# Folding the attention gate into v, and reordering VectorE's work ahead of the first expert tile

### Which function is being tuned?

```
mod = (silu(c) @ wmod).reshape(4, 6, 1, 128)      # sa, ca, ga, sb, cb, gb for each batch
ga, gb = sign(.) * max(abs(.), 0.25)              # 0 counts as positive
h = layernorm(x) * (1 + ca) + sa                  # x: 4 x 512 x 128, float32
q, k, v = h @ Wq + bq, h @ Wk + bk, h @ Wv + bv
s = causal(q @ k.T / sqrt(128)); e = exp(s - max over the whole batch)
x = x + ga * ((e / sum(e over the whole batch)) @ v)
h = layernorm(x) * (1 + cb) + sb
# top 2 of 8 experts by h @ gate_w + gate_b, softmax of the two
# expert: z = (h @ w1 + b1) * (h @ w2 + b2); y = silu(z @ wg + bg) @ w3 + b3
x = x + gb * (sum of the two experts' y by weight)
```

### What was edited?

The gate now multiplies `v` when it is taken from PSUM, and the sum with x is one operation that reads PSUM, the reciprocal and x. The bias of `v` is put into PSUM by TensorE, as one product of three rows of bf16 parts that GpSimd cuts from it; the first batch's `v` uses bank 7, the others bank 3. For the second layer norm the guess of the reciprocal root lies in PSUM (the last columns of bank 3), and the Newton steps are ordered anew around it. `v` is taken ahead of the logits and the top two. The first tile's sum and product come before the last batch's positions; the four parts of the table of tiles follow tiles 2, 3, 4 and 6 instead of 0, 1, 2 and 4. The wait for the bias load, the two loads of the gates and the waits of TensorE are set to match.

```diff
+        rs2 = psum[:, 3, T - 2 * NB:T].rearrange("p (a n) -> p a n", a=2)
-        TABLE_AT = (0, 1, 2, 4)
+        TABLE_AT = (2, 3, 4, 6)
...
+            pool.wait_ge(bv_loaded, 16)
+            for n in range(2):
+                done(nc.gpsimd.tensor_copy(bv_parts[:], bv3[:]))
+                done(nc.gpsimd.tensor_scalar(bv_cut[:], bv_parts[:], past[0:3, n:n + 1], None, ALU.mult))
+                done(nc.gpsimd.tensor_tensor(bv3[:], bv3[:], bv_cut[:], ALU.subtract))
+            nc.gpsimd.tensor_copy(bv_parts[:], bv3[:]).then_inc(bv_ready, 1)
...
+            def refine2_begin(b):
...
+                vec.scalar_tensor_tensor(out=even, in0=mv[:, 1, rows, 1], scalar=EPS, in1=guess,
+                                         op0=ALU.add, op1=ALU.mult).then_inc(newton2_step, 1)
+                vec.scalar_tensor_tensor(out=shift, in0=mv[:, 1, rows, 0], scalar=-1.0, in1=guess,
+                                         op0=ALU.mult, op1=ALU.mult).then_inc(shift_ready, 1)
+                dve.wait_ge(newton2_step, 2 * b + 1)
+                vec.scalar_tensor_tensor(out=odd, in0=even, scalar=-0.5, in1=guess, op0=ALU.mult, op1=ALU.mult) \
+                    .then_inc(newton2_step, 1)
...
+                vec.scalar_tensor_tensor(out=rstd[:, 1, rows], in0=odd, scalar=1.5, in1=guess,
+                                         op0=ALU.add, op1=ALU.mult).then_inc(norm2_ready, 1)
+                vec.scalar_tensor_tensor(out=nmr[:, 1, rows], in0=odd, scalar=1.5, in1=shift,
+                                         op0=ALU.add, op1=ALU.mult).then_inc(norm2_ready, 1)
...
-                vec.tensor_tensor(v[:, b % 2], psum[:, 3].rearrange("p (j d) -> p j d", j=J),
-                                  bv_bc[:].unsqueeze(1).to_broadcast([P, J, P]), ALU.add).then_inc(v_ready, 1)
+                vec.tensor_tensor(v[:, b % 2], psum[:, v_in(b)].rearrange("p (j d) -> p j d", j=J),
+                                  over_j(ga, b), ALU.mult).then_inc(v_ready, 1)
...
-                    vec.scalar_tensor_tensor(out=att[:], in0=psum[:, 7].rearrange("p (j d) -> p j d", j=J),
-                                             scalar=rinv[:, 0:1], in1=over_j(ga, b), op0=ALU.mult, op1=ALU.mult) \
-                        .then_inc(att_ready, 1)
-                    dve.wait_ge(att_ready, b + 1)
-                    vec.tensor_tensor(x[:, b], att[:], x[:, b], ALU.add).then_inc(x1_ready, 1)
+                    mine = x[:, b]
+                    vec.scalar_tensor_tensor(out=mine, in0=psum[:, 7].rearrange("p (j d) -> p j d", j=J),
+                                             scalar=rinv[:, 0:1], in1=mine, op0=ALU.mult, op1=ALU.add) \
+                        .then_inc(x1_ready, 1)
...
                 if b == B + 1:
+                    expert.load(0)
                     xt_rest(0)
                     xt_rest(1)
+                    first_sum(0)
+                    expert.load(1)
+                    first_product(0)
                 if b >= B:
                     positions(b - 2)
                     probs(b - 2)
...
+                mm(acc, ones_bf[0:3, :], bv_parts[:].unsqueeze(1).to_broadcast([3, J, P]), start=True, stop=False,
+                   skip_group_check=True)
                 for j in range(J):
-                    ins = mm(psum[:, 3, j * P:j * P + P], ht[:, j * P:j * P + P], wv[:], start=True, stop=True)
+                    ins = mm(acc[:, j * P:j * P + P], ht[:, j * P:j * P + P], wv[:], start=False, stop=(j == J - 1),
+                             skip_group_check=True)
```

More of the change, by code:

```diff
@@ L90, in adaln_block @@
         bqk = sb("bqk", [P, 2])
-        bv_bc = sb("bv_bc", [P, P])
+        bv3 = sb("bv3", [3, P])
+        bv_cut = sb("bv_cut", [3, P])
+        bv_parts = sb("bv_parts", [3, P], BF16)
+        past = sb("past", [P, 2])
         gate_w = sb("gate_w", [P, E])
@@ L114, in adaln_block @@
         ln_v = sb("ln_v", [P, 2, NB])
-        rs0 = sb("rs0", [P, 2, NB])
+        rs0 = sb("rs0", [P, NB])
         newton_a = sb("newton_a", [P, 2, NB])
@@ L130, in adaln_block @@
         rinv = sb("rinv", [P, 1])
-        att = sb("att", [P, J, P])
         rows = sb("rows", [P, 2, J, K2, RW])
@@ L212, in adaln_block @@
         mod_ready = sem("mod_ready")
-        gates_loaded = sem("gates_loaded")
+        ga_loaded = sem("ga_loaded")
+        gb_loaded = sem("gb_loaded")
+        bv_loaded = sem("bv_loaded")
+        bv_ready = sem("bv_ready")
         w_hi_ready = sem("w_hi_ready")
@@ L236, in adaln_block @@
         rinv_ready = sem("rinv_ready")
-        att_ready = sem("att_ready")
         x1_ready = sem("x1_ready")
@@ L240, in adaln_block @@
         rs2_ready = sem("rs2_ready")
+        newton2_step = sem("newton2_step")
+        shift_ready = sem("shift_ready")
         norm2_ready = sem("norm2_ready")
@@ L301, in turned2_in, with v_in @@
             return (7, 7, 1, 2)[b]
+        def v_in(b):
+            return 7 if b == 0 else 3
         def weights(n):
@@ L331, in _ @@
                     sp.dma_start(bqk[:, n:n + 1], col(w)).then_inc(small_loaded, 16)
-            sp.dma_start(bv_bc[:], row(bv_in).to_broadcast([P, D])).then_inc(small_loaded, 16)
+            sp.dma_start(bv3[:], row(bv_in).to_broadcast([3, D])).then_inc(bv_loaded, 16)
             sp.dma_start(gate_w[:], gate_w_in).then_inc(small_loaded, 16)
@@ L343, in _ @@
             sp.wait_ge(gates_stored, 16)
-            for n, g in enumerate((ga, gb)):
-                sp.dma_start(g[:], gate_rows[:, n].unsqueeze(0).to_broadcast([P, B, D])).then_inc(gates_loaded, 16)
+            sp.dma_start(ga[:], gate_rows[:, 0].unsqueeze(0).to_broadcast([P, B, D])).then_inc(ga_loaded, 16)
+            sp.dma_start(gb[:], gate_rows[:, 1].unsqueeze(0).to_broadcast([P, B, D])).then_inc(gb_loaded, 16)
             w3_v = w3_in.rearrange("e (c p) d -> p c e d", c=FC)
@@ L447, in _ @@
             nc.gpsimd.memset(pad[:, AT_TO:AT_TO + 1].bitcast(I32), 1 << 20).then_inc(pad_ready, 1)
+            for n in range(2):
+                done(nc.gpsimd.tensor_scalar(past[:, n:n + 1], part_f[:], float(n + 1), None, ALU.is_ge))
+            pool.wait_ge(bv_loaded, 16)
+            for n in range(2):
+                done(nc.gpsimd.tensor_copy(bv_parts[:], bv3[:]))
+                done(nc.gpsimd.tensor_scalar(bv_cut[:], bv_parts[:], past[0:3, n:n + 1], None, ALU.mult))
+                done(nc.gpsimd.tensor_tensor(bv3[:], bv3[:], bv_cut[:], ALU.subtract))
+            nc.gpsimd.tensor_copy(bv_parts[:], bv3[:]).then_inc(bv_ready, 1)
             def weights_lo(n):
@@ L464, in refine1 @@
                 rows = slice(first * J, last * J)
-                mv1, guess = mv[:, 0, rows], rs0[:, 0, rows]
+                mv1, guess = mv[:, 0, rows], rs0[:, rows]
                 even, odd = newton_a[:, 0, rows], newton_b[:, 0, rows]
@@ L572, in rsqrt_guess @@
                 act.wait_ge(act_step, lns[0])
-                ac(rs0[:, layer, blocks], ln_v[:, layer, blocks], ACT.Exp, scale=-0.5).then_inc(done, 1)
+                ac(rs2[:, 0, blocks] if layer else rs0[:, blocks], ln_v[:, layer, blocks], ACT.Exp, scale=-0.5) \
+                    .then_inc(done, 1)
             def ht_take(b):
@@ L588, in qk_round @@
                 if b == 0 and n == 0:
-                    act.wait_ge(small_loaded, 80)
+                    act.wait_ge(small_loaded, 64)
                 ac(qk[:, n], psum[:, 1 + n], ACT.Identity, bias=bqk[:, n:n + 1]).then_inc(qk_ready, 1)
@@ L609, in normalise2 @@
             def normalise2(b):
-                act.wait_ge(norm2_ready, b + 1)
+                act.wait_ge(norm2_ready, 2 * b + 2)
                 if b >= 2:
@@ L746, in variances, with refine1 @@
                 ins.then_inc(done_sem, 1)
-            def refine_begin(layer, b, rs_ready):
+            def refine1(b):
                 rows = slice(b * J, b * J + J)
-                guess, even, odd = rs0[:, layer, rows], newton_a[:, layer, rows], newton_b[:, layer, rows]
-                dve.wait_ge(rs_ready, b + 1)
-                done(vec.scalar_tensor_tensor(out=even, in0=mv[:, layer, rows, 1], scalar=EPS, in1=guess,
+                guess, even, odd = rs0[:, rows], newton_a[:, 0, rows], newton_b[:, 0, rows]
+                dve.wait_ge(rs1_ready, b + 1)
+                done(vec.scalar_tensor_tensor(out=even, in0=mv[:, 0, rows, 1], scalar=EPS, in1=guess,
@@ L754, in refine_begin @@
                                               op0=ALU.add, op1=ALU.mult))
                 done(vec.scalar_tensor_tensor(out=odd, in0=even, scalar=-0.5, in1=guess, op0=ALU.mult, op1=ALU.mult))
-            def refine_end(layer, b):
-                rows = slice(b * J, b * J + J)
[L759 to L763, removed]
+                done(vec.scalar_tensor_tensor(out=rstd[:, 0, rows], in0=odd, scalar=1.5, in1=guess,
+                                              op0=ALU.add, op1=ALU.mult))
@@ new lines, in refine1 @@
+                done(vec.scalar_tensor_tensor(out=nmr[:, 0, rows], in0=mv[:, 0, rows, 0], scalar=-1.0,
```

(99 more changed lines are left out.)

### Where does the old version spend its time?

One profiled execution on the slowest core, in us unless ns is written; L12 is line 12 of the kernel. 1 busy time (PEld: TensorE's weight loads), 2 busy tenths in 40 slices (PEclk: granted clock), 3 DMA queues, 4 the chain that ended last, 5 costly groups with the idle time before them and its releaser, 6 DMA issues.

```text
span 203.9 us, 4449 instructions
## 1 busy us (share of the span) xinstructions
PE 159.9 (78%) x1017; PEld 134.4 (66%) x1017; DVE 146.7 (72%) x474; ACT 118.6 (58%) x304; POOL 108.8 (53%) x152
## 2 busy tenths in 40 slices
PE   0799950798865955559999999999999999997400
PEld 0555720685845934337889999999998999996300
DVE  2686399438685888468787877888878877883494
ACT  5246900586825332232688888888887888886300
POOL 7005995065937776776745544445554554445410
PEclk9999997579997575555999999999999999999955
DMA  5894755994001111344313122212211372040045
GB/s 167 203 344 137 213 169 169 359 347 103 0 3 52 54 52 52 71 114 107 115 57 81 52 63 55 70 42 65 54 52 50 86 208 61 30 131 17 6 138 171
DMA packets 30521, 22.02 MB, mean 108 GB/s; under 512 B 3207, under 2 KB 29327, under 8 KB 30496
## 3 DMA queue, kind: packets, MB, share of 16 engines
q1 hardware_dynamic: 26640, 16.72, 29.7%
q0 software_dynamic: 2272, 4.24, 6.4%
q10 hardware_dynamic: 1584, 0.79, 1.3%
HBM read 15.85 MB, written 6.34 MB: 109 GB/s over the span
## 4 chain that ended last, share of the span: by engine, by line
PE 63%; DVE 18%; DMA 6%; issue 5%; POOL 4%; SPq 1%; ACT 1%; DVEq 1%; POOLq 0%
PE psum L1275 8%; DVE x L939 5%; PE psum L1039 5%; PE psum L1264 5%; PE psum L1041 5%; PE psum L1040 5%; PE psum L1266 4%; PE psum L1265 4%; PE psum L1245 4%; PE psum L1254 4%; PE psum L1117 4%; POOL xs_rows L514 3%; PE psum L1074 2%; PE psum L1066 2%; PE psum L1172 2%
## 5 line engine op out<-in xcount | busy, mean ns | idle before, releaser
L530 POOL DMA_INDIRECT y_rows<-y,xg x39 | 45.4, 1165 | 46.4 <-ACT y L695 45.6
L514 POOL DMA_INDIRECT xs_rows<-rows,pos_i x32 | 31.6, 987 | 14.4 <-issue 9.0
L1004 DVE TENSOR_TENSOR h2t<-psum,rec 128x512 f32<-128x512 f32 x39 | 27.0, 692 | 15.6 <-PE psum L1041 14.9
L456 POOL TENSOR_TENSOR rec<-raw,rec 128x256 fp32r<-128x256 f32 x32 | 22.5, 748 | 11.3 <-ACT rec L603 11.3
L1264 PE MATMUL psum<-rec,zt_hi 128*128 x78 | 25.7, 329 | 0.9 <-ACT psum L689 0.9
L1275 PE MATMUL psum<-rec,st 128*128 x156 | 23.9, 275 | 0.9 <-DVE y L1024 0.9
L1265 PE MATMUL psum<-rec,zt_lo 128*128 x78 | 22.1, 283 | 0.0
L1039 PE MATMUL psum<-rec,xt 128*128 x39 | 19.7, 505 | 3.0 <-DVE h2t L1004 3.0
L1266 PE MATMUL psum<-rec,zt_hi 128*128 x78 | 22.0, 282 | 0.0
L1275 PEld LDWEIGHTS psum<-rec,st 128*128 128x128 f32 x156 | 20.6, 190 | 1.3 <-issue 1.3
L718 ACT ACTIVATE ht<-psum 128x256 f32<-128x256 f32 x39 | 15.0, 385 | 10.4 <-PE psum L1266 10.1
(11 more groups left out here) (178 smaller groups left out, 374.9 us busy)
## 6 DMA issues: line engine op xcount, KB each, us to landing
xg<-xs_rows SPq DMA_DIRECT2D x39, 65.0 KB, 1.9
raw<-in_L_ffn_w_dram SPq DMA_DIRECT2D x8, 256.0 KB, 4.6
raw<-in_L_ffn_wg_dram SPq DMA_DIRECT2D x4, 512.0 KB
rec<-in_L_ffn_b_dram SPq DMA_DIRECT2D x2, 1024.0 KB, 7.7
raw<-y_rows SPq DMA_DIRECT2D x3, 512.0 KB, 4.5
x<-in_L_attn_x_dram SPq DMA_DIRECT2D x4, 256.0 KB, 4.7
rec<-in_L_ffn_w_dram SPq DMA_DIRECT2D x2, 512.0 KB, 6.8
rec<-in_L_ffn_bg_dram SPq DMA_DIRECT2D x1, 1024.0 KB, 11.3
```

The source lines that it names most:

```text
L456: ins = nc.gpsimd.tensor_tensor(lo[:, e, half], full[:, e, half], hi[:, e, half].bitcast(F32), ALU.subtract)
L514: nc.gpsimd.indirect_dma_start(xs_rows, bass.IndirectOffsetOnAxis(pos_i[:, n:n + 1].bitcast(U32), axis=0), rows[:, b % 2, j, k], None).the ...
L530: nc.gpsimd.indirect_dma_start(y_rows, bass.IndirectOffsetOnAxis(xg[:, t % XR, AT_TO:AT_TO + 1].bitcast(U32), axis=0), y[:, t % YR], None, ...
L1004: vec.tensor_tensor(x12[:], psum[:, UP], b12, ALU.add).then_inc(m_x12, 1)
```

### How fast was the old version?

| what | value |
|---|---|
| time, median of 3 runs | 205.2 us |
| the profiled execution's own time | 205.72 us, span 203.9 us |
| busy | PE 159.9 us, DVE 146.7 us, ACT 118.6 us, POOL 108.8 us |
| chain that ended last | PE 63%, DVE 18%, DMA 6%, issue 5%, POOL 4% |
| of it `x` at L939 | 5% of the span |
| L939, sum of `att` and x, batches 0, 1, 2 | 9.10, 1.28, 0.69 us |
| L1185, a bf16 product of 256 columns | 0.42 us |
| L514, the sends to the experts' regions | 32, 987 ns each |

### Did it help?

Run time went down by 3.4%.

The changed kernel took 198.5 us (median of 4 runs, 197.81 to 199.2), the kernel before 205.4 us beside it: a ratio of 0.9662 with a 95% interval of 0.9616 to 0.9708. The span of the profiled execution fell from 203.9 to 196.1 us.

What follows compares the result with a forecast made beforehand. VectorE and GpSimd were taken to bound the kernel by turns until the first tiles are gathered, then TensorE. Gains of 9.1 + 1.5 + 1 less 1 make 10.6 us: 194.6 us, range 191.5 to 198 us.

Steps and rivals of the forecast that it cites:

- the hold and that it passes on: First batch's sum of `att` and x, shut out by GpSimd: 9.1 us go, sends start about 9 us earlier.
- The strongest rival: Statistics or Newton steps, still reading SBUF, are held until GpSimd is done: 9 us return, 206.2 us; chance of slower 0.03.
- the hand-over to the tiles: After the first tiles are gathered, TensorE sets the end at some 2.4 us a tile, which the diff leaves alone.
- the first tile's earlier sum: Ahead of the last positions: removes most of a 2 us wait; counted 1 us, as later tiles may await sends.
- The bias products: Four products on `v`, estimated at about 0.4 us each; together with the later `v` charged 1 us.

### Why was the prediction right in its mechanism and wrong in its size?

**The main cause.** In the kernel before, the first batch's sum of `att` and x, two tiles in SBUF, took 9.10 us: VectorE was held until GpSimd's run of weight splitting had ended. In the changed kernel the sum takes one input from PSUM and takes 0.75 us, and the sends to the experts begin 11.1 us earlier (48.48 instead of 59.59 us). Taking the sum apart again through SBUF made it 9.29 us long and the kernel 2.0% slower than the one before the change. Giving only the old sum a PSUM operand, with the same two operations, made it 0.69 us and the old kernel 2.6% faster. So it is the place of the operands, not the lower count of operations. That GpSimd is what holds VectorE is read from the ends: in four kernels the held operation ended 0.02 to 0.55 us after GpSimd's run, wherever that run ended (33.54, 33.64, 34.05, 34.14 us). No run took the weight work away from GpSimd.

**Right: the hold and that it passes on.** The prediction took the 9.10 us as VectorE being held by GpSimd, and expected them to go and the sends to begin about 9 us earlier, by way of ScalarE's queue, GpSimd's next weights and VectorE. The trace shows all of these move: ScalarE's wait for the first batch's statistics fell from 10.40 to 1.24 us, GpSimd's wait for ScalarE in the weight work from 11.3 to 1.9 us in all. But what released the first send in both kernels was VectorE, for which GpSimd, done with its weights, still waited 3.13 us before and 1.69 after. So VectorE's own order set the first send, and the path through ScalarE and GpSimd's weights was done 3.1 us ahead of it, now 1.7. The sends came 11.1 us earlier, more than expected: the statistics for the second layer norm began 8.18 us earlier for the first batch, 10.98 and 11.85 us earlier for the next two.

**The strongest rival was real, and the guess in PSUM kept it off.** The prediction named a hold on the statistics or on the Newton steps, which refine the reciprocal root of the second layer norm, as the way to 206.2 us, and wrote that these still read SBUF. It did not see that the move of their first guess to PSUM, which it left out of its sum, takes that hold away; that the 9 us did not come back there was luck of the forecast. The statistics, with one SBUF input, were not held (0.87 us in GpSimd's run). With the guess back in SBUF the fused sum still took 0.75 us, but the first Newton step was held 5.38 us for four elements, and the kernel took 205.55 us, a ratio of 0.996 to the kernel before. The change needs both: the sum and the Newton steps out of the two-input SBUF form.

The Trainium skill names the operations in "SBUF — State Buffer", section "Who interferes with whom": a VectorE instruction with two SBUF inputs contends with a GpSimd instruction that reads SBUF, one with at most one SBUF input, outside the modes that use two ports, does not. The runs agree on which are held: 9.10, 9.29, 5.38 and 4.81 us with two SBUF inputs, 0.75, 0.69 and 0.15 us with one of them in PSUM. How long a hold lasts is taken from the runs alone.

**Wrong: the hand-over to the tiles.** The prediction wrote that TensorE sets the end after the first tiles, at 2.4 us a tile that the diff leaves alone, and it counted a net gain of 1 us for the first tile's earlier sum, because the sends might hold up the first later tile. The first tile did gain 1.8 us beside the earlier sends (from 2.0 to 0.2 us behind TensorE's product), and began 13.4 us earlier. Then 4.8 us were given back at one place: the step from tile 7 to tile 8 (counted from 0) took 7.17 instead of 2.40 us. The releaser was not the sends but the table of tiles, from which the gathers of later tiles take where their rows lie, and whose last part the change moves from tile 4 to tile 6. The diff showed that move, and the sum had no term for it. The gather of tile 9, the first that needs the table, waited 3.0 us for it; TensorE waited 2.79 us for the gather, then ran with a granted clock of 0.72 of full speed on average between 97 and 103 us, its products at 0.42 instead of 0.28 us. With the table's four parts put back after tiles 0, 1, 2 and 4, and nothing else, the kernel took 194.03 us (ratio 0.940 instead of 0.966), the step was 2.40 us and the clock between 97 and 103 us was 1.00. So 198.5 us lies just above the range of 191.5 to 198 us, and what lifts it out is this one term: 0.940 of 205.2 us would be 192.9 us, an estimate.

**Partly luck: how near the number came.** The terms of the sum add up to 10.6 us, but the first tile began 13.4 us earlier. So the gain ahead of the tiles was put 2.8 us too low and the loss of 4.8 us at the table was not priced, and the first error hides part of the second.

**Not taken apart.** The bias products (0.37 and 0.24 us in the chain for the first two batches) and `v` ahead of the top two were not measured alone, so what the sends and the first tile gained beyond the forecast is not shared out among the smaller parts. Each bias product took 0.37 us, near the 0.4 us that it was priced at, but by luck: the price came from a product of 256 columns at a granted clock of 0.50 (0.42 us), and these have 512 columns, the first two at a granted clock of 1.00.

### What carries over to other kernels?

When a small VectorE operation takes many times its usual span, look at what GpSimd does in the same stretch: if the operation has two SBUF inputs, put one of them in PSUM, and then do the same for the next such operation, or the hold only moves there (here from a sum, 9.10 us, to a step on four elements, 4.81 us). When a stage is made earlier, follow every producer that the next stage needs, and price each moved deadline in the diff: here a table two tiles later took back 2.6 of a possible 6.0 per cent (ratios of 0.966 and 0.940). A stall of TensorE can cost more than its own length: here 2.79 us of waiting made one step 4.77 us longer, and the products behind the wait ran at the lower clock.

### What was not expected of the hardware?

The hold lasted not for one GpSimd instruction but for the rest of a run: with the guess back in SBUF, the Newton step that began at 28.69 us was held for 5.38 us by a run of instructions that began about 0.69 us apart (10.99 us for 16). The run ended because GpSimd had nothing ready left, and that came of the hold itself: ScalarE had split four parts of the weights, GpSimd's 16 instructions take the rests of these four, and ScalarE's next split stood behind work that waited for VectorE (10.40 us in the kernel before, 5.64 us with the guess in SBUF). In the changed kernel, where neither the sum nor the steps were held, ScalarE split two more parts during the run and GpSimd went on to 24 instructions. So in these kernels the held operation waited for all the work that GpSimd had ready.

In the kernel before, the second batch's sum of two SBUF tiles began in another run of the same instructions and took only 1.28 us; GpSimd's instruction beside it took 1.18 us, where the first of that run took 0.73. Timelines of VectorE and GpSimd:
```profile
45.33 1.28 DVE L939 TENSOR_TENSOR x<-att,x 128x512 f32<-128x512 f32 x1
...
46.01 1.18 POOL L456 TENSOR_TENSOR rec<-raw,rec 128x256 fp32r<-128x256 f32 x1
```
Why an operation gets in between two instructions in one run and waits for the end in another is not shown by these runs.

After the wait of 2.79 us TensorE's products took 0.42 us until about 102 us, at the lower of its two clocks (1.2 GHz, a granted clock of 0.50 between 99 and 101 us), and then 0.28 us again, at the higher (2.4 GHz). Below are a window of the changed kernel (from and to, length, busy times of the five engine rows, TensorE's granted clock as a share of full speed, DMA share, GB/s) and TensorE's timeline: the same product (L1322) before the wait, soon after it and later.
```profile
99.00:101.00 2.00, 2.00 (x11) 2.00 (x10) 0.00 (x0) 0.83 (x3) 0.00 (x0) 0.50 0.29 75
...
93.24 0.28 PE L1322 MATMUL psum<-rec,zt_lo 128*128 x1
...
99.48 0.41 PE L1322 MATMUL psum<-rec,zt_lo 128*128 x1
...
102.65 0.28 PE L1322 MATMUL psum<-rec,zt_lo 128*128 x1
```
